# The second expert layer of a small vision transformer, token by feature instead of feature by token

## What was changed

`outputs` takes the hidden activations as the stationary operand (128 tokens, of which 111 count) and the columns of W2 as the moving one (192 features), so that a tile of three slots comes out token by feature in one PSUM bank: 18 matmuls a tile, three tiles a block. The bank for a tile is `y_ps[t % 2]`. `h` after attention is written to a DRAM buffer during the attention groups, and GpSimd gathers it back by slot with an indirect DMA (27 gathers of 112 rows), adding the gated bias to it. VectorE adds the gated result, and each slot's image is stored to its row of the output by two DMAs whose row is held in a register; the 17 empty slots are stored behind the output. The routing computes which image a slot takes, instead of which slot an image takes. Only the slots of blocks 0 and 1 are sorted ahead of the loop, a third by each of three engines; the others are sorted by ScalarE, three after every second GELU. The memset of `x_sorted` goes. The tokens of Q and K are kept in a buffer of their own with contiguous columns, and GpSimd's copy for the values now writes three replicas instead of two. The fillers before the blocks go from 36 to 8.

```diff
+        h_rows = nc.dram_tensor("h_rows", (ROWS, DIM), F32, kind="Internal").ap()
-        xn_t = xn_room[:, 0:3 * GI * TK].rearrange("p (s i a k) -> p s i a k", s=3, a=TRI, k=TOK)
+        xn_t = xn_room[:, 0:3 * GI * TK].rearrange("p (i a k) -> p i a k", a=TRI, k=TOK)
+        xn_c = sb("xn_c", [128, 3, GT], F16)
...
+        def store_image(eng, slot, row):
+
+            t, a = slot // TI, slot % TI
+            for p, n in ((0, WIDE), (WIDE, TOK - WIDE)):
+                eng.dma_start(out[at(row + p, n), :], h_slot[a * TOK + p:a * TOK + p + n, t, :]).then_inc(stored, 16)
...
+            for n in range(NG - 5, NG):
+                store(n)
+            sp.wait_ge(h_stored, 16 * stores)
+            sp.wait_ge(targets_ready, 1)
+            target_regs = [sp.alloc_register(f"sp_target{i}") for i in range(TI)]
+            for t in range(STILES):
+                rows = targets(sp, target_regs, t * TI)
+                sp.wait_ge(y_taken, t + 1)
+                for a in range(TI if t < STILES - BT else TI - 1):
+                    store_image(sp, t * TI + a, rows[a])
...
-                pool.tensor_copy(xn_t[:, :, :, 1:TRI, :].rearrange("p s i a k -> p (s i) a k"),
-                                 xn_t[:, :, :, 0:1, :].rearrange("p s i a k -> p (s i) a k")
-                                 .broadcast_to([128, 3 * GI, TRI - 1, TOK])).then_inc(xt_spread, 1)
+                pool.tensor_copy(xn_t, xn_c[:].rearrange("p s (i k) -> p (s i) k", k=TOK).unsqueeze(2)
+                                 .broadcast_to([128, 3 * GI, TRI, TOK])).then_inc(xt_spread, 1)
...
-            pool.memset(sort_room[:], 0.0).then_inc(sort_zeroed, 1)
...
+            def gather_h(t):
+
+                pool.indirect_dma_start(h_slot[:, t, :], None, h_rows[:],
+                                        bass.IndirectOffsetOnAxis(ap=row_i[:, t:t + 1], axis=0),
+                                        bounds_check=ROWS - 1, oob_is_err=True).then_inc(h_gathered[t % GATHERS], 16)
...
+            for j in range(BLOCKS):
                 for m in range(FM):
...
+                    gelu(j, m, e[j])
+                    if m % 2 == 0 and j + 2 < BLOCKS:
+                        to = (j + 2) * BI + m // 2 * TI
+                        sort(range(to, to + TI))
+            act.wait_ge(targets_ready, 1)
+            for t in range((BLOCKS - 1) * BT, STILES):
+                rows = targets(act, source_regs[0:1], t * TI + TI - 1)
+                act.wait_ge(y_taken, t + 1)
+                store_image(act, t * TI + TI - 1, rows[0])
...
-                                       xn_t[:, slot, :, 0, :], start=(i == 0), stop=(i == len(PARTS) - 1))
+                                       xn_c[:, slot, :], start=(i == 0), stop=(i == len(PARTS) - 1))
...
-            keep_busy(36)
+            keep_busy(8)
...
+            def outputs(j, e, step):
+
+                t, half = j * BT + step // 2, step % 2
+                if half == 0 and t == 0:
+                    pe.wait_ge(targets_ready, 1)
+                if half == 0 and t >= 2:
+                    pe.wait_ge(y_taken, t - 1)
+                for m in range(half * FM // 2, (half + 1) * FM // 2):
+                    pe.wait_ge(hid_low, j * FM + m + 1)
+                    for i, (xh, wh) in enumerate(((0, 0), (0, 1), (1, 0))):
+                        first = (((j % 2) * 2 + xh) * FM + m) * HW + step // 2 * TT
+                        mm = pe.matmul(y_ps[t % 2][:, 0:DIM], hid_flat[:, first:first + 128],
+                                       w2_hl[:, wh, at((e * FM + m) * DIM, DIM)],
+                                       start=(m == 0 and i == 0), stop=(m == FM - 1 and i == 2))
+                if half == 1:
+                    mm.then_inc(y_done, 1)
...
+            def take(t):
+
+                dve.wait_ge(y_done, t + 1)
+                dve.wait_ge(bias_added, t + 1)
+                dve.scalar_tensor_tensor(out=h_slot[:, t, :], in0=y_ps[t % 2][0:SR, 0:DIM], scalar=gate_y[:, t:t + 1],
+                                         in1=h_slot[:, t, :], op0=ALU.mult, op1=ALU.add).then_inc(y_taken, 1)
```

More of the change, by code:

```diff
@@ L64 @@
 BW = BI * TOK
+HW = BW - TT + 128
 BLOCKS = (IMAGES + EXPERTS * (BI - 1)) // BI
 ROUND = -(-IMAGES // BI)
+SLOTS = BLOCKS * BI
+STILES = SLOTS // TI
+BT = BI // TI
+SR = 112
+ROWS = IMAGES * TOK
 W_GROUPS = 8
+GATHERS = 4
+WIDE = TOK // 16 * 16
 def pairs_of(g):
@@ L256, in vit_layer @@
         hid_low = sem("hid_low")
-        y_done = sem("y_done")
[L258 to L263, removed]
+        h_gathered = [sem(f"h_gathered{i}") for i in range(GATHERS)]
+        bias_gated = sem("bias_gated")
+        bias_added = sem("bias_added")
+        empty_ready = sem("empty_ready")
+        targets_ready = sem("targets_ready")
+        y_done = sem("y_done")
+        y_taken = sem("y_taken")
+        h_stored = sem("h_stored")
         stored = sem("stored")
@@ L285, in vit_layer, with sources, targets, experts @@
         TURN2_BANK = [2] * (NG - 2) + [1, 0]
[L287 to L294, removed]
-            return [eng.snap(reg, min_val=0, max_val=EXPERTS - 1) for reg in regs]
[L297 to L305, removed]
+        def sources(eng, regs, first):
+            eng.load(regs, source_i[0:1, first:first + len(regs)])
+            return [eng.snap(reg, min_val=0, max_val=(IMAGES - 1) * TOK) for reg in regs]
+        def targets(eng, regs, first):
+            eng.load(regs, target_i[0:1, first:first + len(regs)])
+            return [eng.snap(reg, min_val=0, max_val=ROWS + (SLOTS - 1) * TOK) for reg in regs]
+        def store_image(eng, slot, row):
+            t, a = slot // TI, slot % TI
+            for p, n in ((0, WIDE), (WIDE, TOK - WIDE)):
+                eng.dma_start(out[at(row + p, n), :], h_slot[a * TOK + p:a * TOK + p + n, t, :]).then_inc(stored, 16)
+        def experts(eng, regs, first):
+            eng.load(regs, expert_i[0:1, first:first + len(regs)])
+            return [eng.snap(reg, min_val=0, max_val=EXPERTS - 1) for reg in regs]
         @block.sync
@@ L322, in _, with store @@
                 sp.dma_start(dst[:], src).then_inc(expert_loaded, 16)
+            stores = 0
+            def store(n):
+                nonlocal stores
+                sp.wait_ge(h2_ready, n + 1)
+                first = n * TILES
+                parts = ((first, TILES, TI),) if n + 1 < NG else ((first, 1, TI), (first + 1, 1, IMAGES % TI))
+                for t, count, images in parts:
+                    rows = images * TOK
+                    dst = h_rows[t * TT:t * TT + count * rows, :].rearrange("(t p) d -> p t d", t=count)
+                    for a, b in ((0, rows // 16 * 16), (rows // 16 * 16, rows)):
+                        sp.dma_start(dst[a:b], h[a:b, t:t + count, :]).then_inc(h_stored, 16)
+                        stores += 1
             for g in range(3, NG):
@@ L326, in _ @@
                 if g == 3:
-                    for dst, src in ((b1_sb, b1), (b2_sb, b2), (tile_sel_sb, tile_sel), (slot_sel_sb, slot_sel),
-                                     (steps_sb, steps), (fold_sb, fold), (wg_sb, wg), (order_sb, order)):
+                    for dst, src in ((b1_sb, b1), (b2_sb, b2), (row_index_sb, row_index), (row_sel_sb, row_sel),
+                                     (steps_sb, steps), (wg_sb, wg), (order_sb, order)):
                         sp.dma_start(dst[:], src).then_inc(expert_loaded, 16)
[L331 to L342, removed]
+                if g >= 5:
+                    store(g - 5)
+            for n in range(NG - 5, NG):
[8 more added lines that the diff above has]
+                    store_image(sp, t * TI + a, rows[a])
+            sp.wait_ge(stored, 16 * 2 * SLOTS)
         @block.gpsimd
@@ L413, in _ @@
             inverse_std(NG - 1, 1)
-            pool.wait_ge(places_ready, 2)
-            pool.wait_ge(sort_zeroed, 1)
+            pool.wait_ge(embedded, NG * TILES)
+            pool.wait_ge(qkv_high, 2)
+            pool.wait_ge(qkv_low, 2)
+            pool.memset(hid_hl[:, :, :, :, BW:HW].rearrange("p b k m t -> p (b k m) t"), 0.0).then_inc(hid_padded, 1)
+            pool.wait_ge(sources_ready, 2)
             pool.wait_ge(xt_high[1], NG)
             pool.wait_ge(xt_low[1], 2 * NG)
-            place_regs = [pool.alloc_register(f"pool_place{i}") for i in range(8)]
@@ L420, in _ @@
-            with pool.Fori(*POOL_SORTS) as b:
-                for k, to in enumerate(places(pool, place_regs, b * 8)):
-                    pool.tensor_tensor(x_sorted[:, :, at(to, TOK)], xs[:, :, at((b * 8 + k) * TOK, TOK)],
+            source_regs = [pool.alloc_register(f"pool_source{i}") for i in range(OWN)]
+            for j in range(2):
+                for k, start_at in enumerate(sources(pool, source_regs, j * BI + 2 * OWN)):
+                    to = j * BI + 2 * OWN + k
+                    pool.tensor_tensor(x_sorted[:, :, to * TOK:(to + 1) * TOK], xs[:, :, at(start_at, TOK)],
@@ new lines, in _ @@
```

(170 more changed lines are left out.)

212 lines of the change are left out of this document (67 added, 145 removed).

## The computation

```python
h = tokens(x)                                   # (64, 37, 192)
h = h + attention(layernorm(h))                 # 12 heads, causal, w + 8 * (B @ A)
x = layernorm(h)
scores = softmax(mean(x, axis=1) @ Wg.T)        # (64, 3)
sel = top_k(scores, 1)
y = gelu(x @ W1[e] + b1[e]) @ W2[e] + b2[e]     # 192 -> 768 -> 192, per expert
out = h + scores[sel] * y[sel]
```

## The kernel as it stood

| | before |
|---|---|
| time, median of 3 runs | 336.16 us |
| the profiled execution's own time | 336.25 us |
| its span in the profile | 334.3 us |
| TensorE busy | 297.0 us (89%) |
| VectorE busy | 219.2 us (66%) |
| ScalarE busy | 142.4 us (43%) |
| GpSimd busy | 99.6 us (30%) |
| granted TensorE clock, mean | 0.965 |
| DMA, mean | 47 GB/s |

### Profiler output for the unedited kernel

The page is one execution under the profiler, slowest core; times in us unless marked ns, Lnnn a source line. Parts: engine busy times, 40 slices in busy tenths (PEclk is TensorE's granted clock), DMA queues, the critical chain, the costliest instruction groups (busy, mean ns, idle before and its releaser), DMA issues.

```text
span 334.3 us, 8913 instructions
## 1 busy us (share of the span) xinstructions
PE 297.0 (89%) x3145; PEld 233.2 (70%) x3146; DVE 219.2 (66%) x569; ACT 142.4 (43%) x342; POOL 99.6 (30%) x165
## 2 busy tenths in 40 slices
PE   8998998989989899999898758887999999999675
PEld 3686787878878787878787657543666666666564
DVE  0448487887969595969696947567855555554254
ACT  1132435454454555453636233135544444443331
POOL 0316418171625344453627142205000000000231
PEclk9999999999999999999999979999999999999855
DMA  6893202020201111020000000000000000000034
GB/s 208 286 421 129 82 3 84 3 84 2 82 5 39 45 12 73 2 85 1 2 2 2 2 1 2 2 0 0 3 0 3 2 0 0 0 0 0 19 86 116
DMA packets 7346, 15.76 MB, mean 47 GB/s; under 512 B 2122, under 2 KB 5132, under 8 KB 7056
## 3 DMA queue, kind: packets, MB, share of 16 engines
q1 hardware_dynamic: 6346, 15.00, 13.4%
q10 hardware_dynamic: 966, 0.28, 0.4%
HBM read 13.46 MB, written 1.82 MB: 46 GB/s over the span
## 4 chain that ended last, share of the span: by engine, by line
PE 51%; DVE 23%; issue 11%; ACT 7%; DMA 3%; POOL 2%; ACTq 1%; POOLq 1%; DVEq 0%
PE turn_ps L839 7%; PE score_ps L825 6%; PE work_ps L825 6%; PE att_ps L699 6%; PE att_ps L839 5%; PE work_ps L630 4%; ACT k_x L469 4%; DVE row_max L953 4%; DVE v_bd L943 3%; DVE row_sum L965 3%; PE score_ps L672 3%; DMA causal_sb<-in_causal 3%; PE work_ps L651 3%; DVE xn L915 2%; PE score_ps L603 2%
## 5 line engine op out<-in xcount | busy, mean ns | idle before, releaser
L367 POOL TENSOR_TENSOR prob<-prob,inv_sum 128x444 f32<-128x444 f32 x32 | 29.7, 931 | 78.5 <-DVE inv_sum L970 78.5
L474 ACT ACTIVATE prob<-prob 128x444 f32<-128x444 f32 x32 | 18.4, 574 | 75.8 <-DVE prob L958 75.8
L614 PE MATMUL work_ps<-early 128*111 128x192 f32 x264 | 47.3, 329 | 3.0 <-DVE h L896 3.0
L614 PEld LDWEIGHTS work_ps<-early 128*111 128x111 f32 x264 | 41.9, 176 | 5.2 <-DVE h L896 4.6
L699 PE MATMUL att_ps<-prob_t,v_bd 111*64 111x37 f32 x512 | 21.6, 232 | 14.2 <-ACT prob_t L482 14.1
L436 POOL TENSOR_TENSOR prob<-staged,one 128x74 f32<-128x74 f32 x21 | 6.1, 310 | 92.4 <-DVE staged L1137 81.8
L1125 DVE CAST early<-hid 128x333 f32 (+1 forms) x54 | 18.1, 335 | 23.4 <-ACT hid L567 23.2
L699 PEld LDWEIGHTS att_ps<-prob_t,v_bd 111*64 111x64 f32 x512 | 17.9, 140 | 21.2 <-ACT prob_t L482 20.4
L839 PE MATMUL turn_ps<-early,w2a_hl 128*128 128x333 f16 x162 | 31.9, 306 | 0.7 <-ACT staged L573 0.7
L1127 DVE TENSOR_TENSOR early<-hid,early 128x333 f32 (+1 forms) x54 | 27.4, 507 | 7.5 <-DVE early L1125 2.1
L651 PE MATMUL work_ps<-qkv_hl,xn_room 128*128 128x192 f16 x320 | 30.0, 246 | 0.2 <-DVE v_bd L943 0.2
(11 more groups left out here) (130 smaller groups left out, 553.8 us busy)
## 6 DMA issues: line engine op xcount, KB each, us to landing
early<-in_x SPq DMA_DIRECT2D x10, 666.0 KB, 4.1
staged<-in_w SPq DMA_DIRECT2D x1, 2304.0 KB, 9.2
staged<-in_w SPq DMA_DIRECT2D x1, 1728.0 KB, 14.0
out<-h SPq DMA_DIRECT2D x10, 144.0 KB
early<-in_x SPq DMA_DIRECT2D x2, 333.0 KB, 6.7
early<-in_tok_w SPq DMA_DIRECT2D x2, 288.0 KB, 4.2
early<-in_w_in SPq DMA_DIRECT2D x1, 576.0 KB
out<-h SPq DMA_DIRECT2D x10, 22.5 KB
```

Of the source, the lines that this page charges most:

```text
L367: pool.tensor_tensor(pr, pr, inv_sum[i % 2][:].unsqueeze(2).broadcast_to([128, HEADS, TOK]), ALU.mult).then_inc(prob_ready, 1)
L614: mm = pe.matmul(work_ps[2][0:TT, t * DIM:(t + 1) * DIM], x_sb[n % 2][:, k, t * TT:(t + 1) * TT], tok_w_sb[:, k, :], start=(k == 0), stop= ...
```

## A guess before measuring

The prediction took the expert stage to be bound by TensorE from 233.34 us on. It summed 336.2 - 18 (tail) - 6 (head) - 2 (Q and K) + 5 (output matmuls) + 2 (stalls) + 3 (sorts) + 1 (stores) = 321 us, range 313 to 335.

## Timing with the edit

Change in run time: +4.2%.

The changed kernel takes 350.32 us (median of four runs, 349.09 to 351.80) where the kernel before takes 336.35 us (335.82 to 337.21). The ratio is 1.0415, with a 95% interval of 1.0359 to 1.0471: it is slower. The profiled execution took 351.38 us, and its span is 349.3 us.

A forecast was written before the change was run, and what follows sets the result against it.

The forecast's parts named there:

- the allowance for the stores: Expert stage, SyncE's queue: six issues a tile cost 2.7 to 3.6 us and a register load; 1 us of lag added.
- its doubt: Whether SyncE's six stores and register load for each tile keep up with TensorE's tile period of about 3.1 us.
- its strongest way to slower: SyncE's stores at 0.6 us an issue plus 0.8 us of register loads: 4.4 us a tile, about 359 us; slower 0.17.
- The tail that goes: After the last expert matmul: 22.9 us of picks, turns, additions and stores removed, 5 us allowed instead, 18 us saved.
- The head: Before block 0, which no longer waits for all 64 sorts: 6 us saved of the 10 us from the place matmul.
- The output matmuls: Expert blocks: 30 matmuls of 333 columns become 54 of 192, +0.6 us a block, 5 us added in all.
- The stalls of the first and last blocks: First and last expert blocks: about 2 us more, since a tile by token needs three hidden chunks at once.
- ScalarE's sorts in the loop: Expert loop: 63 sorts at 0.284 us on ScalarE, with 21 register loads, 3 us added.
- Contiguous Q and K columns: Q and K matmuls: may take 0.1 us off each 1.17 us of ten matmuls, 2 us saved over the kernel.
- 10 us for the blocks: Expert blocks: added terms of 5 us for output matmuls, 2 us for stalls and 3 us for ScalarE's sorts.

## Afterwards

### Why the prediction was wrong

The prediction was 321 us, faster, with a range of 313 to 335; measured were 350.3 us, slower. The main cause is the queue of SyncE: storing image by image costs it 4.0 us a tile of three images (a register load of 0.92 us, and six issues at about 0.3 us with 0.2 us of register instructions and gaps around each), while TensorE delivers a tile every 2.9 us. SyncE stored the first tile at 241.3 us, was behind from there on, and issued its last store at 347.7 us, 38 us after the last addition. With the rows of the stores fixed when the kernel is built, so that the loads and the register instructions fall away and the 162 stores stay, the kernel took 314.6 and, in a second such run, 316.9 us. That is 33 to 36 us less, with all other parts of the change in place.

The step that failed is one term of the sum, the allowance for the stores: "I allow 1 us of lag as the likeliest". The prediction had named the mechanism as its doubt and as its strongest way to slower, at 4.4 us a tile and 359 us. It was 4.0 us and 350 us. The 2.7 to 3.6 us that it gave six issues held (2.9 us), and TensorE's period was 2.9 us where it had 3.1. But its sum counted the register load, which it named beside the issues, for almost nothing, and set a lag that grows with each of 27 tiles as a constant. Its rival path had 0.8 us for that load, and the trace of the kernel before bears that out, with loads of up to eight registers at medians of 0.77 to 0.83 us on three engines:

```profile
L289 POOLq TENSOR_LOAD <-place_i x13: 323/788/2036, 224.0 to 328.1; - x13
```

With 0.8 us even the low end makes 3.5 us a tile against 3.1 us, which is 0.4 us in each of 27 tiles, so 11 us and not 1. Measured, the load alone takes 0.92 us of a 2.9 us period, and the kernel lost 33 to 36 us. Loading the rows of 27 slots at a time brought 335.0 us; with the loads kept and one image of three stored by register it was 338.5 us; with one store of 32 rows for an image instead of two stores, 317.6 us. Each moved the time by what it took from SyncE's sequence, not by bytes: a time limited by the transfers would have stayed at 350 us in the first. With one store of all 37 rows it stayed at 348.5 us, because the queue then stood still inside the issues, of which the longest took 2.4 us.

The other terms, point by point:

- The tail that goes, 18 us saved net of 5 us: right. In the second run with the stores' rows fixed the last matmul ended at 309.5 us and the span at 315.0 us, 5.5 us later; before, 22.9 us passed.
- The head, 6 us saved: about right. The blocks began at 228.6 instead of 233.3 us, 4.7 us earlier, and at 226.0 us, 7.3 us earlier, in the first run with the stores' rows fixed. The two differ in dips of the clock (the last point of the document).
- The output matmuls, 5 us added: too much. Nine of 192 columns take 0.74 us, 0.082 us each, so 54 take 4.45 us against 4.3 us for the 30 of before, some 1.5 us in all. The prediction took 0.091 us each from twenty that stood alone.
- The stalls of the first and last blocks, 2 us: right in size, and only in part for the reason given, that a tile needs three hidden chunks at once. Block 1 took 10.6 us from its first matmul to that of block 2 (232.86 to 243.41), where the later blocks take 8.7 us; the last block's matmuls ran without a stall. The chain of waits in block 1 runs through VectorE's halves, one after the other, which were slower than before (the last section); how much of the 1.9 us comes from them was not tried:

```profile
236.89 0.60 DVE early L1157
...
237.51 0.75 DVE early L1159
238.27 0.64 DVE early L1157
```

- ScalarE's sorts in the loop, 3 us added: from 240 us on nothing of it came, as TensorE was busy for 59.92 of the 60 us to 300 us. What they add to the 2 us of block 1 was not tried.
- Contiguous Q and K columns, 2 us saved: ten matmuls went from 1.17 to 1.13 us. TensorE's busy time from 20 to 200 us is 159.8 us before and 159.9 us after; nothing came of it at the end.

Without the stores' lag the sum would have been 320 us, and the runs without it give 314.6 to 317.6 us. The measured terms add up: the stage from the first block's start to TensorE's last matmul takes 80.9 us against 78.1, so 336.3 - 17.4 (tail) - 4.7 (head) + 2.9 (blocks) = 317.1 us, and with the head of 7.3 us it is 314.5 us. The prediction's 10 us for the blocks were 7 too many and its 2 us for Q and K never came, which partly cancelled; so it was in part luck that the forecast without the stores came within 3 to 5 us. The queue that had been nearly idle before was the new bottleneck.

### What to carry to other kernels

When a change turns a few large transfers into many small ones, cost the issuing queue like an engine: count its instructions in one period, register loads and address arithmetic among them, and compare the sum with the period of the engine that feeds it. A queue that is 1.1 us too slow in each of 27 periods ends 30 us late (38 us here, where the last three tiles came 1.5 us apart), and no engine's busy share shows it; the sign is a queue that waited once, for its first item, and never again. Before merging two issues into one, look at how the rows divide over the DMA engines: here 37 rows in one store were as slow as 32 and 5 in two.

### What the runs showed of the hardware that was not expected

- A register load is dear and not constant. Three registers took 0.92 us behind stores of 32 and 5 rows and 0.67 us behind stores of 32 rows alone; 27 registers took 2.3 us ahead of the stores and 5.7 us among them. What stretches it was not tried.
- A row from a register instead of a fixed one did not lengthen the issue (0.31 against 0.32 us in the median) and cost some 0.13 us around it: fixed rows follow each other at some 0.36 us, rows from registers at 0.46 to 0.51 us.
- Stores of 37 rows had one packet under way at nearly any time (a share of 0.07 of 16 DMA engines), and the issuing queue stood still in the issue, for 0.66 us in the median and up to 2.4 us. Stores of 32 rows took 0.31 us in the median.
- VectorE's halves got slower beside GpSimd's new work, in the same instructions. In the time this cost nothing here, since SyncE set the end, and from 240 us on TensorE hardly waited (59.92 of 60 us busy); in block 1 its stall of 1.9 us ran through them. The groups of the changed kernel from 226 us on have means of 467 and 659 ns:

```profile
L1159 DVE TENSOR_TENSOR early<-hid,early 128x333 f16<-128x333 f32 x54 | 35.6, 659 | 1.8
...
L1157 DVE CAST early<-hid 128x333 f16<-128x333 f32 x54 | 25.2, 467 | 8.5 <-ACT hid L615 8.0
```

  Before they took 335 and 507 ns. The timeline of the changed kernel shows up to 0.84 and 0.75 us while GpSimd is busy, and 0.34 and 0.51 us once it has ended, from 300 us on; that the two engines hinder each other is argued from this, not shown by a run:

```profile
272.68 0.84 DVE L1157 CAST early<-hid 128x333 f16<-128x333 f32 x1 [0.21 <-ACT hid L615]
273.55 0.75 DVE L1159 TENSOR_TENSOR early<-hid,early 128x333 f16<-128x333 f32 x1
...
304.73 0.34 DVE L1157 CAST early<-hid 128x333 f16<-128x333 f32 x1 [0.25 <-ACT hid L615]
305.11 0.51 DVE L1159 TENSOR_TENSOR early<-hid,early 128x333 f16<-128x333 f32 x1
```

- With 8 fillers (matmuls whose result is not used) instead of 36 ahead of the blocks the granted clock fell there in four of the seven traces and not in three. In the changed kernel it was 0.79 on average from 222 to 230 us, so for about 3.4 us at 1.2 instead of 2.4 GHz, after TensorE had stood idle between small matmuls of the routing, and the eight fillers took 3.25 us. In the first run with the stores' rows fixed TensorE stood idle between the same matmuls, the clock stayed at 1.00, the fillers took 1.90 us, and the blocks began 2.6 us earlier; 1.3 us of these were there ahead of the fillers, where an earlier dip differs as well (0.83 against 0.91 on average from 185 to 205 us). What decides it is not shown, and 36 fillers were not tried with the rest of the change:

```profile
225.52 3.25 PE L637 MATMUL score_ps<-filler 128*128 128x512 f16 x8
```

```profile
224.26 1.90 PE L634 MATMUL score_ps<-filler 128*128 128x512 f16 x8
```
